# VectorE copies in the two steps beside Gelu, a first wo product that opens its bank, and three reorderings in a fused two-part transformer kernel

## What was changed

In steps 22 and 23 of a double VectorE copies the transposed probabilities out instead of ScalarE. The product of a row of zeros that opened the bank B_Y is gone in both parts: the first product with wo of a batch opens the bank, and the wait for the residual (or for the sum in the first part) stands right ahead of it. ScalarE handles all projections of a step ahead of the turned chunks of that step (they meet in one step, 11, with different halves). fx_hi is copied from f_x instead of computed from the bank, and TensorE waits only for f_x before it reuses the bank. GpSimd adds b2 to the residual rows (keep_rows) after the last norm of the batch instead of between the third and the fourth.

```diff
+        F_RELIEF = (22, 23,)
...
         def att_pe(...)
                     pe.wait_ge(a.o_sb.sem, a.o_sb.after(it, p + 1))
+                    new = opens(p)
                     for t in range(TT):
                         last = nc.tensor.matmul(bank[B_Y][:, t * DM:(t + 1) * DM], o_t[:, p % 2, t * P:(t + 1) * P], wo_of(p),
-                                                start=False, stop=False, skip_group_check=True)
+                                                start=new and t == 0, stop=False, skip_group_check=True)
...
         # GpSimd, double
                     if ffn:
                         pool.wait_ge(lw2.sem, lw2.after(weights_of(l, place), 16 * (NF + 2)))
-                        keep_rows(slot, fi, l_res.after(it, 0))
                         pool_rstd(pool, FT, f_var, fi, f_mom)
...
                     norm_chunk(1, 3, it + 1)
+                    if ffn:
+                        keep_rows(slot, fi, l_res.after(it, 0))
...
         # ScalarE, affine
-                nc.scalar.activation(fx_hi[:, :], bank[b][:, :], ACT.Identity, bias=lnb_c[:, 0:1],
-                                     scale=lng_c[:, 0:1]).then_inc(f_hi.sem, 1)
+                act.wait_ge(f_aff.sem, f_aff.after(fi, 1))
+                nc.scalar.activation(fx_hi[:, :], f_x[:, :], ACT.Copy).then_inc(f_hi.sem, 1)
...
         # ScalarE, side
                             if n is not None:
                                 project(z, n, it + ahead)
+                        for z, ahead, _, c4 in events(i, not last):
                             if c4 is not None:
                                 keep_chunk(z, c4, it + ahead)
...
         # ScalarE and VectorE, second part
-                    att_act(act, B, it, span(B, first, last), B_SPANS, start, side, False, none)
+                    att_act(act, B, it, span(B, first, last), B_SPANS, start, side, False,
+                            lambda i: fi is not None and i + e * LH in F_RELIEF)
-                            lambda h: 3.0e38, nothing, side, behind, False, B_SPANS, none)
+                            lambda h: 3.0e38, nothing, side, behind, False, B_SPANS,
+                            lambda i: fi is not None and i + e * LH in F_RELIEF)
...
         # TensorE, first part, before
-                        if kind in ("first", "head") and i == 4:
-
-                            pe.wait_ge(z_done.sem, z_done.after(b, 0))
-                            nc.tensor.matmul(bank[B_Y][:, 0:S], zero_b[0:1, 0:P], zero_b[0:1, 0:S], start=True, stop=True)
...
+                    def opens(p):
+
+                        if kind not in ("first", "head") or p != 0:
+                            return False
+                        pe.wait_ge(z_done.sem, z_done.after(b, 0))
+                        return True
...
         # TensorE, second part
-                        if i == 4:
-
-                            pe.wait_ge(l_res.sem, l_res.after(it, 0))
-                            nc.tensor.matmul(bank[B_Y][:, 0:S], zero_b[0:1, 0:P], zero_b[0:1, 0:S], start=True, stop=True)
...
                         if s == F_TURN + 1:
-                            pe.wait_ge(f_hi.sem, f_hi.after(fi, 1))
+                            pe.wait_ge(f_aff.sem, f_aff.after(fi, 1))
...
+                    def opens(p):
+
+                        if p != 0:
+                            return False
+                        pe.wait_ge(l_res.sem, l_res.after(it, 0))
+                        return True
```

More of the change, by code:

```diff
@@ L70, in block_program @@
         mask_l = sb("mask_l", [P, 288 + P + LOCAL])
-        zero_b = sb("zero_b", [1, 256], BF16)
         neg_half = sb("neg_half", [P, 16])
@@ L426, in att_values, with att_pe @@
                 pv(h).then_inc(a.pv.sem, 1)
-        def att_pe(pe, a, it, where, before, beside, scores, tr, pv, wo_of):
+        def att_pe(pe, a, it, where, before, beside, scores, tr, pv, opens, wo_of):
             steps, there = where
@@ L699, in _ @@
             nc.gpsimd.memset(mask_l[:, 0:288], 0.0).then_inc(const_ready.sem, 1)
-            nc.gpsimd.memset(zero_b[:, :], 0.0).then_inc(const_ready.sem, 1)
             nc.gpsimd.memset(neg_half[:, :], -0.5).then_inc(const_ready.sem, 1)
@@ L704, in _ @@
             pool.sem_inc(f_lo.sem, 1)
-            pool.wait_ge(const_ready.sem, 5)
+            pool.wait_ge(const_ready.sem, 4)
             nc.gpsimd.affine_select(out=ident[:, :], in_=ident[:, :], compare_op=ALU.not_equal, fill=1.0, base=0,
@@ L717, in _ @@
                                     pattern=[[1, 160]], channel_multiplier=-1).then_inc(const_ready.sem, 1)
-            pool.wait_ge(const_ready.sem, 10)
+            pool.wait_ge(const_ready.sem, 9)
             nc.gpsimd.affine_select(out=mask_w[:, P:384], in_=mask_w[:, P:384], compare_op=ALU.is_ge, fill=NEG, base=P,
@@ L724, in _ @@
                                     pattern=[[-1, 160]], channel_multiplier=1).then_inc(const_ready.sem, 1)
-            pool.wait_ge(const_ready.sem, 13)
+            pool.wait_ge(const_ready.sem, 12)
             nc.gpsimd.tensor_copy(mask_l[:, 288:288 + P], mask_l[:, P + LOCAL:288]).then_inc(const_ready.sem, 1)
@@ L1159, in _ @@
             dve.wait_ge(ld_small.sem, N_SMALL)
-            dve.wait_ge(const_ready.sem, 16)
+            dve.wait_ge(const_ready.sem, 15)
             def keep_xt(b):
@@ L1440, in _ @@
                 pe.sem_inc(g.sem, 1)
-            pe.wait_ge(const_ready.sem, 16)
+            pe.wait_ge(const_ready.sem, 15)
             pe.wait_ge(split_lo.sem, KV + 2)
@@ L1535, in pv @@
                         return last
-                    att_pe(pe, A, it, span(A, kind == "first", kind == "last"), before, nothing, scores, tr, pv,
+                    def opens(p):
[3 more added lines that the diff above has]
+                        return True
+                    att_pe(pe, A, it, span(A, kind == "first", kind == "last"), before, nothing, scores, tr, pv, opens,
                            wo_of)
@@ L1717, in wo_of @@
                         return wo_l[:, p % LP, :]
-                    att_pe(pe, B, it, span(B, first, last), before, side, scores, tr, lambda h: pv(h, it), wo_of)
+                    def opens(p):
[3 more added lines that the diff above has]
+                        return True
+                    att_pe(pe, B, it, span(B, first, last), before, side, scores, tr, lambda h: pv(h, it), opens, wo_of)
             for z in range(2):
```

## The program it belongs to

```python
# x: 8 x 256 x 128, f32
x = layernorm(x + attn(x))        # 64 query heads, 8 key heads of 64, window 128, a sink per head
y = x
for i in range(6):                # 16 heads of 64, window 32
    y = attn_layer(shift(y), Wqkv[i], q_scale[i], k_scale[i], Wo[i]) + y
    y = ffn_layer(shift(y), ln_g[i], ln_b[i], W1[i], b1[i], W2[i], b2[i]) + y
x = layernorm(x + y)

def attn_layer(x):                # q, k: l2norm * scale, rotary; softmax((q k) * 8, masked) v, then @ Wo
def ffn_layer(x):                 # xn = layernorm(x) * g + b; a, gate = split(xn @ W1 + b1)
    return a * gelu(gate) @ W2 + b2   # inner size 341
```

## Where the time went without the edit

| what | before |
|---|---|
| median of three runs | 3575.28 us |
| the profiled execution: its own time, its span | 3574.48 us, 3572.7 us |
| busy: TensorE, VectorE, ScalarE, GpSimd | 91%, 69%, 76%, 61% |
| chain that ended last | PE 50%, issue 14%, DVE 13%, POOL 10%, ACT 8% |
| product with zeros in the second part (L1649) | 48 times, median 278 ns |
| table load, then Gelu of two blocks (L1067) | 24 times 1283 ns, 24 times 1058 ns |
| VectorE busy from 2080 to 2090 us (steps 3 to 5 of a batch) | 9.83 of 10 us |
| granted TensorE clock, mean | 0.98 of full speed |

### Profiler output for the unedited kernel

One profiled execution on the slowest core, in us unless ns is written; L12 is line 12 of the kernel. 1 busy time (PEld: TensorE's weight loads), 2 busy tenths in 40 slices (PEclk: granted clock), 3 DMA queues, 4 the chain that ended last, 5 costly groups with the idle time before them and its releaser, 6 DMA issues.

```text
span 3572.7 us, 95237 instructions
## 1 busy us (share of the span) xinstructions
PE 3244.9 (91%) x22856; PEld 2818.7 (79%) x22856; DVE 2454.7 (69%) x8922; ACT 2725.3 (76%) x6837; POOL 2178.2 (61%) x2724
## 2 busy tenths in 40 slices
PE   7999999999997899998998989898998889998996
PEld 6999999999996677777777777777777777777775
DVE  4666656666665677776777777776777767777775
ACT  5777777777775687887788877887888878888884
POOL 3344344344443777776777777776777767777772
PEclk9999999999998899999999999999999999999998
DMA  3111011011011000010000000000000000010000
GB/s 108 42 41 38 37 39 42 37 39 41 37 43 46 22 8 7 11 32 10 5 7 14 29 10 7 11 31 11 7 6 12 29 10 6 11 32 10 7 7 16
DMA packets 90039, 85.47 MB, mean 24 GB/s; under 512 B 57718, under 2 KB 69620, under 8 KB 88564
## 3 DMA queue, kind: packets, MB, share of 16 engines
q1 hardware_dynamic: 89588, 80.53, 6.9%
HBM read 24.85 MB, written 1.05 MB: 7 GB/s over the span
## 4 chain that ended last, share of the span: by engine, by line
PE 50%; issue 14%; DVE 13%; POOL 10%; ACT 8%; DMA 2%; DVEq 1%; ACTq 1%; SPq 1%; POOLq 0%
PE bank L1532 9%; PE bank L1416 6%; PE bank L1418 6%; PE bank L1417 5%; PE bank L462 5%; PE bank L1512 4%; POOL r_s L860 4%; PE bank L1590 4%; PE bank L1613 3%; DVE ssum L1274 3%; POOL rinv L862 2%; PE bank L454 2%; DVE s_m L478 2%; PE bank L1581 2%; ACT qk_raw L1028 2%
## 5 line engine op out<-in xcount | busy, mean ns | idle before, releaser
L519 ACT ACTIVATE p_e<-s_m,row_min 128x128 f32<-128x128 f32 (+2 forms) x2560 | 954.3, 426 | 3.7 <-DVE row_min L478 3.4
L478 DVE CUSTOM_DVE_ANT_0 s_m<-bank,mask_l,q_neg 128x128 f32<-128x128 f32 (+1 forms) x1536 | 498.4, 361 | 354.7 <-PE bank L1590 330.3
L862 POOL TENSOR_TENSOR rinv<-sfl,neg_half 128x8 f32<-128x8 f32 x384 | 692.8, 1804 | 0.0
L478 DVE CUSTOM_DVE_ANT_0 s_m<-bank,mask_w,sink_g 128x128 f32<-128x128 f32 (+1 forms) x1024 | 386.6, 415 | 382.0 <-PE bank L1418 248.4
L535 ACT ACTIVATE p_t<-bank 128x256 f32<-128x256 f32 (+2 forms) x1024 | 452.0, 441 | 143.3 <-PE bank L1512 67.1
L860 POOL TENSOR_TENSOR r_s<-turns 128x512 f32<-128x512 f32 x384 | 518.9, 1351 | 30.7
L1590 PE MATMUL bank<-f_arena 128*128 128x256 f32 (+1 forms) x1536 | 513.5, 417 | 15.1 <-issue 14.6
L1613 PE MATMUL bank<-v_both,p_t 128*128 128x65 f32 x3072 | 438.6, 266 | 52.3 <-DVE o_n L508 26.7
L1613 PEld LDWEIGHTS bank<-v_both,p_t 128*128 128x128 f32 x3072 | 406.1, 192 | 73.0 <-issue 41.7
L1532 PEld LDWEIGHTS bank<-v_both,p_t 128*128 128x128 f32 x3072 | 399.3, 192 | 52.4 <-ACT p_t L535 26.3
L1532 PE MATMUL bank<-v_both,p_t 128*128 (+1 forms) x3072 | 412.1, 270 | 3.6 <-DVE o_n L508 1.1
(11 more groups left out here) (178 smaller groups left out, 8096.4 us busy)
## 6 DMA issues: line engine op xcount, KB each, us to landing
w_stage<-wr_arena SPq DMA_DIRECT2D x40, 384.0 KB, 2.6
raw<-in_wqkv SPq DMA_DIRECT2D x7, 1536.0 KB, 6.1
w_stage<-wr_arena SPq DMA_DIRECT2D x40, 256.0 KB, 2.3
w_stage<-wg_arena SPq DMA_DIRECT2D x24, 384.0 KB, 2.6
raw<-v_both SPq DMA_DIRECT2D x192, 32.5 KB, 1.9
w_stage<-wg_arena SPq DMA_DIRECT2D x24, 256.0 KB, 2.3
wo_l<-in_wo_l SPq DMA_DIRECT2D x12, 256.0 KB, 2.8
f_in<-x_cur SPq DMA_DIRECT2D x24, 128.0 KB
```

What stands on the lines that cost most here:

```text
L478: nc.vector.tensor_tensor_reduce(out=a.s_m[h % a.ring][:, e * w:(e + 1) * w], in0=bank[B_S[t]][:, e * w:(e + 1) * w], in1=mask[e], scale=s ...
L519: last = nc.scalar.activation(a.p_e[h % a.ring][:, o:o + w], a.s_m[h % a.ring][:, e * w:(e + 1) * w], ACT.Exp, bias=row_min[:, c:c + 1], s ...
L862: nc.gpsimd.tensor_tensor(rinv[:, buf, :], sfl[:, buf, :], neg_half[:, 0:HC], ALU.pow).then_inc(lp_inv.sem, 1)
```

## Measured

New time over old: 0.9863, so faster.

The changed kernel takes 3524.81 us (median of 4 executions, 3522.64 to 3527.97) against 3574.28 us (3569.35 to 3578.22): a ratio of 0.9863 with a 95% interval of 0.9846 to 0.9880, about 49 us less. The span of the profiled execution is 3522.9 us against 3572.7 us.

A forecast was written before the change was run, and what follows sets the result against it. The prediction took TensorE, busy 91% of the span, to set the end. Its terms, 28.7 + 19 + 12 + 8 + 12 = 80 us, were cut to about 80%, 62 us: 3513 us, range 3475 to 3556 us.

The forecast's parts named there:

- TensorE's idle time: Over the span, TensorE busy 91%: a change is worth the idle time it removes that does not return at the next wait.
- a flat discount: Over the whole sum of terms, 80 us: about 80% of it taken, 62 us, since the engines feed each other in a ring.
- TensorE's wait for r_n: GpSimd's residual sum plus bias (1.31 us), moved behind the norms, should take this wait with it, 28.7 us in all.
- the way to a slower kernel: Next batch's first norm delayed 1.31 us, feed-forward's turn delayed: new waits of 2.5 us per double, about 3590 us; slower 0.04.
- The wait for qk_raw: Evicting the projection ahead of the turned chunk ends this wait, 19.0 us.
- The wait for wv_hi: Releasing the bank at the first affine result instead of the second ends most of 13.6 us, say 12.
- VectorE's copies beside Gelu: Two steps beside Gelu: ends the 23.9 us wait for p_t, but counted as 0.35 us in 23 doubles, 8 us.
- the product with zeros and the wait ahead of it: Product removed (13 us), residual wait (21.6 us) moved behind its step's scores and projections: 12 of 35 us counted.

## Looking back

### Why the prediction was right

The forecast was 3513 us, 62 us less than before, in a range of 3475 to 3556 us; the measured time is 3524.81 us, 49 us less. TensorE's idle time was the right thing to count. The main cause of the gain is the order of work in steps 11 to 15 of a double (a double is two batches of the second part, 32 steps, 24 doubles in all), the three reorderings on GpSimd and ScalarE: with them undone together the kernel took 3562.18 us, a ratio of 0.9977 to the kernel before instead of 0.9863. Two of the three carry it, the later sum of the residual and b2 and the projection ahead of the turned chunk: in steps 11 to 15, undone one at a time, they lengthen the median double by 0.78 and 0.58 us, all three undone together by 1.40 us, and the third alone not at all; no run undid just these two together. That the forecast lies only 12 us from the measured time is partly luck: most of its terms were too large, one was worth nothing, and a flat discount made up for much of it. Point by point:

- GpSimd's sum of the residual and b2, 1.30 us, stood between the third and the fourth norm of queries and keys, and TensorE's wait for r_n, 28.7 us, was taken to vanish with it. The mechanism is right, the size is not: 9.9 us of the wait stay, and with this move alone undone the kernel took 3532.49 us, 8 to 10 us more. The fourth norm starts earlier by the sum, but is itself recorded with 1.52 us instead of 1.04 us, since it now starts 0.08 us after a product of VectorE instead of 0.22 us before one, so TensorE still waits 0.43 us; and the sum now delays the norms of the next batch: the wait for q_neg in step 21 is 0.39 us a double instead of 0.25. This delay, with that of the feed-forward's turn behind the later chunk, had been named as the way to a slower kernel, with new waits of 2.5 us per double; measured, the two are 0.14 us each.
- The wait for qk_raw, the projection that ScalarE evicted behind the turned chunk, 19.0 us, was counted in full. It went, and with the old order alone put back the kernel took 3537.39 us, 10 to 16 us more. Of the two places only step 12 kept most of its gain; in step 28 half was given back one step later, in a wait of 0.23 us for q_neg.
- The wait for wv_hi, 13.6 us, was counted with 12 us for the earlier release of the bank, at the first affine result instead of the second. This term is the worst: it is worth nothing beside the others. With the affine results as before, and all else changed, the trace shows 0.9 us of that wait and steps 11 to 15 of 17.13 us against 17.14. TensorE waits there for q_neg anyway, 0.63 us in that run and 0.54 us with the whole change, and the second result is there by then.
- VectorE's copies beside Gelu were given 8 us instead of the 23.9 us of the wait that they end, since TensorE would meet the wait for the turned chunk soon after. The size held: without them the kernel took 3530.10 us, 6 to 8 us more. The reason held in part: of the 1.09 us a double that went in step 23, the turned chunk in step 24 takes back only 0.16 us (0.53 instead of 0.37). The larger share goes to a cost that was put at nothing. The copies on VectorE are not free: in step 23 TensorE now waits 0.58 us for o_n, which VectorE produces behind its copies, and without them the waits for o_n are 11.7 us shorter.
- Of the product with zeros and the wait ahead of it, 35 us together, 12 us were counted, with VectorE's load as the reason for the discount. With both back a double takes 96.56 us, the same as without: steps 3 to 7 take 13.55 us before, 13.56 us after. Of the whole, some 2 to 4 us are real by the trace, 2.4 us of them ahead of the first turn of a feed-forward; the median of the timed executions, 3529.78 us, is 5 us above that of the whole change, with intervals that overlap. The reason was also incomplete. In step 2 a projection starts that must pass ScalarE, VectorE and GpSimd before TensorE can turn it in step 5; TensorE arrived later before because of the wait, and now waits 0.39 us for p_t in step 4 and 0.43 us for q_neg in step 5 instead.
- The terms summed to 80 us, of which 62 us, 78%, were taken; 49 us, 62%, came. The discount was applied to the whole, although the terms kept very different shares: about a third of the 28.7 us for r_n, a half to four fifths of the 19.0 us for qk_raw, most of the 8 us for the copies, a third at most of the 12 us for the product with zeros by the trace, and nothing of the 12 us for wv_hi.

In the timelines, first the kernel before around step 11 (start, us, engine line, operation, tiles, idle before and releaser):

```profile
2102.54 1.04 POOL L874 TENSOR_TENSOR r_n<-r_s,rinv 128x512 f32<-128x512 f32 x1 [0.18 <-POOL rinv L862]
...
2103.64 0.66 PE L1581 MATMUL bank<-ident,r_n 128*128 128x128 f32 x4 [1.27 <-POOL r_n L874]
...
2104.33 1.20 ACT L1049 ACTIVATE f_arena<-bank 64x512 f32<-64x512 f32 x2 [1.79 <-PE bank L1581]
...
2105.55 0.60 ACT L1028 ACTIVATE qk_raw<-bank 128x512 f32<-128x512 f32 x1
...
2106.20 0.50 PE L1416 MATMUL bank<-wr_arena,xt_both 128*128 128x512 f32 x1 [0.42 <-ACT qk_raw L1028]
```

Then the kernel after, the same step of the same double:

```profile
2083.38 0.69 DVE L1266 TENSOR_TENSOR turns<-qk_raw,cos_s 128x512 f32<-128x512 f32 x1 [0.77 <-ACT qk_raw L1029]
2083.46 1.52 POOL L874 TENSOR_TENSOR r_n<-r_s,rinv 128x512 f32<-128x512 f32 x1 [0.18 <-POOL rinv L862]
...
2084.77 0.60 ACT L1029 ACTIVATE qk_raw<-bank 128x512 f32<-128x512 f32 x1
...
2085.03 0.66 PE L1588 MATMUL bank<-ident,r_n 128*128 128x128 f32 x4 [0.43 <-POOL r_n L874]
...
2085.93 1.18 ACT L1050 ACTIVATE f_arena<-bank 64x512 f32<-64x512 f32 x2
...
2086.77 0.64 PE L1420 MATMUL bank<-wr_arena,xt_both 128*128 128x512 f32 x1
```

Before, TensorE waited 1.27 us for r_n. ScalarE waited through that, copied the turned chunk (1.20 us) and only then evicted the projection, for which TensorE waited another 0.42 us. After, the norm comes 0.84 us sooner as TensorE sees it (1.27 less 0.43), the sum's 1.30 us less the 0.48 us by which r_n itself has grown beside VectorE's product, and the projection is evicted at 2084.77 us, ahead of the chunk; the product at 2086.77 us waits for nothing. This one step holds the two largest parts of the change.

### What to carry to other kernels

A removed wait of the engine that set the end was worth here what the next waits left of it, not its own length: 28.7 us of waits for r_n gave 8 to 10 us, 13.6 us for wv_hi gave nothing. For each wait that a change removes, look for the producer chain that TensorE meets one or two steps later, and ask whether that chain also starts earlier. Moving work between chunks of an in-order engine, and letting an engine first do what others wait for, gained most of the 49 us here (with all three moves undone the span was 35.5 us longer, of which some 5 us are half clock in steps 16 to 18) without removing one instruction, while the instructions that were removed, and the earlier release of a bank, gained almost nothing.

### What the runs showed of the hardware

The new order made VectorE busier, 2517.1 us instead of 2454.7 us, and the 46 copies account for only some 20 us of that. The second product of the rotation, the same instruction on the same tiles, takes longer. Its group in the list of lines (line, engine, operation, tiles, count | busy, mean ns | idle before), before, then after, then with only the order in step 11 put back:

```profile
L1270 DVE TENSOR_TENSOR turns<-qk_raw,sin_s 128x512 f32<-128x512 f32 x384 | 305.4, 795 | 0.0
```

```profile
L1273 DVE TENSOR_TENSOR turns<-qk_raw,sin_s 128x512 f32<-128x512 f32 x384 | 351.1, 914 | 0.0
```

```profile
L1272 DVE TENSOR_TENSOR turns<-qk_raw,sin_s 128x512 f32<-128x512 f32 x384 | 301.8, 786 | 0.0
```

Its mean went from 795 to 914 ns, and is 786 ns with the old order in step 11. The timeline after shows why, around step 12:

```profile
2086.72 1.68 POOL L860 TENSOR_TENSOR r_s<-turns 128x512 f32<-128x512 f32 x1
...
2087.18 1.77 DVE L1273 TENSOR_TENSOR turns<-qk_raw,sin_s 128x512 f32<-128x512 f32 x1
...
2088.36 2.11 POOL L862 TENSOR_TENSOR rinv<-sfl,neg_half 128x8 f32<-128x8 f32 x1
...
2090.82 0.20 POOL L870 TENSOR_SCALAR q_neg<-rinv 128x8 f32<-128x8 f32 x1 [0.35 <-POOL rinv L862]
...
2091.08 0.66 PE L1588 MATMUL bank<-ident,r_s 128*128 128x128 f32 x4 [0.35 <-POOL q_neg L870]
```

VectorE's product begins while GpSimd's sum r_s runs, and is recorded with 1.77 us instead of 0.68 us; its end, 2088.95 us, less the usual 0.68 us is 2088.27 us, close to the 2088.36 us at which GpSimd starts its next instruction. GpSimd's sum is recorded longer as well, 1.68 us here instead of 1.28 us; it starts at 2086.72 us, during VectorE's first product of the rotation (2086.58 to 2087.26 us). The q_neg that TensorE waits for at the end of these rows stands behind this sum in GpSimd's order. The Trainium skill, in the page "SBUF — State Buffer", section "SBUF: two separate sides", states that VectorE instructions with two inputs in SBUF and GpSimd instructions that read SBUF take a shared pair of ports as an exclusive lock for the whole instruction. The trace agrees: the product has two such inputs, and it ends one undisturbed duration after the sum does, to 0.13 us, and so 1.1 us late. So getting qk_raw earlier gave VectorE and GpSimd more collisions, which is one way in which part of its gain came back as waits for q_neg; no run separates how much.
